# A four-bit quantizer rewritten with one rounding constant per element, half of its magnitude step on ScalarE

## The chip, the cores and the metric

The kernel runs on the eight cores of one Trainium2 chip. Each core takes one of the eight sequences of 2048 tokens and does all four layers on it; the cores exchange nothing. The metric is device time of the slowest core, in microseconds. In the names of the profile PE is the matrix engine (TensorE), DVE is VectorE, ACT is ScalarE, POOL is GpSimd and SP is SyncE, which here only issues transfers.

## The reference, cut to what matters

The model has four layers with a residual around each: a linear-attention layer ("attention A"), a feed-forward layer (FFN), softmax attention ("attention B") and the same FFN with the same weights once more. Before every product of an FFN both operands are rounded to a four-bit grid, in blocks of 16 values that share a scale:

```python
def fp4_quant_dequant(x):
    xb = x.reshape(shape[:-1] + (shape[-1] // BLOCK, BLOCK))     # BLOCK = 16
    scale = jnp.max(jnp.abs(xb), axis=-1, keepdims=True) / 6.0
    scale = jnp.maximum(scale, jnp.float32(1e-12))
    xn = xb / scale
    idx = jnp.searchsorted(_MID, jnp.abs(xn))   # _MID 0.25 0.75 1.25 1.75 2.5 3.5 5
    q = _GRID[idx] * jnp.sign(xn) * scale       # _GRID 0 .5 1 1.5 2 3 4 6
    return q.reshape(shape)

def fp4_linear(x, w):
    return jnp.einsum('bsk,nk->bsn', fp4_quant_dequant(x), fp4_quant_dequant(w))

gate = fp4_linear(x, w_gate)          # 1024 -> 2816
y = fp4_linear(x, w_up)
h = jax.nn.silu(gate) * y
return fp4_linear(h, w_down)          # 2816 -> 1024
```

So three things are quantized: the normalized input of an FFN (1024 values a token), its hidden layer (2816 values a token), and the three weight matrices, once.

## The kernel before, in words

The order of the work is written out by hand. `Em` keeps one list of instructions for each engine, and an instruction waits on semaphores for the counts that the code names. Each engine runs its list strictly in order, so an instruction that waits holds up all that stands behind it on its engine. Every VectorE, ScalarE and GpSimd instruction also waits for the one before it on the same engine.

**Attention A** (`attn_a`, 16 chunks of 128 tokens). A chunk begins with 24 products (line 745) and three maskings on VectorE (line 756); then come six rounds of products (lines 772 and 783), two casts on ScalarE (lines 793 and 799), a product (line 807) and an addition on VectorE (line 816); then a last product (826), the state update, the output product (917) and the residual (557). The stages of the next chunk are dealt into these rounds one by one by `ef`.

**Weight preparation** is woven into attention A. The three weight matrices are cut into 68 tasks of 128 rows by 1024 (60 of them) or 768 columns (8). A task is: load from memory on POOL's queue (`_prep_S1`), quantize on VectorE (`_quant_ov_ops`), eight or six transposing transfers on SP's queue (`_prep_batch`), and two stores on POOL's queue (`_prep_store`). There are two staging buffers: task i and task i + 2 use the same one, which holds the loaded block, then the working values, then the transposed result. So the load of task i + 2 waits for the store of task i, and the first VectorE instruction of task i + 2 waits for that load. `_enqueue_task` puts the pieces of a task into a queue in the order: quantizer instructions of task i, transposes of i, store of i - 1, load of i + 1. Each call of `v`, the function that emits a VectorE instruction of attention A, first takes one piece from the queue, and `bg_fill(k)` takes k more. A piece is taken whether it is ready or not. What is left when attention A ends is emitted by `prep_drain` at the head of the first FFN, or by the instructions of the layer norm ahead of it.

**FFN** (`ffn`, four groups of four token tiles, in both FFNs). For a group: `emit_xq` normalizes and quantizes the input, two tiles at a time as one piece of 2048 columns; the gate and up products run in six steps over the hidden columns (lines 1068 and 1072), with Silu on ScalarE (1080) and a multiplication on VectorE (1087); `hquant` quantizes the hidden layer, one tile of 2816 columns at a time, and has TensorE transpose the result. The order in a group is: gate and up, `hquant` of tiles 0 and 1, `down_pass` (the down product, line 1022) of tiles 0 and 1, `hquant` of tiles 2 and 3, residual of the first pair, `down_pass` of the second pair, `emit_xq` of the next group, residual of the second pair. In TensorE's list the transposes of `hquant` of tile 2 stand behind the first down product, and those of `emit_xq` behind the second.

**The quantizer** (`quant_tile` for the FFNs, `_quant_ov_ops` for the weights) has 20 VectorE instructions: the largest magnitude of each block (line 1122 or 1417), four short ones on the block columns, then clear the sign, scale, six instructions that fold the value piecewise into a uniform grid, two that round by adding and taking away a constant, five that unfold it and multiply by the scale, and two that put the sign back. In the FFNs all of them run on VectorE one behind the other.

Of the kernel before, what the change touches and what calls it, by code (L numbers as in the profile page):

```python
# [16 lines left out]
D = 1024  # L17
# [6 lines left out]
LN_EPS = 1e-5  # L24
ENGINES = ("tensor", "vector", "scalar", "gpsimd", "sync")
# [241 lines left out]
class Builder:  # L267
# [665 lines left out]
    def ffn(self, first):  # L933
# [37 lines left out]
        xn_pair = BC[:, 11264:15360].bitcast(F32)  # L971
        xq_pair = BC[:, 15360:17408]

        def emit_xq(grp, guard):
            tiles = list(range(grp * 4, grp * 4 + 4))
            for pi in range(2):
# [3 lines left out]
                self.quant_tile(xn_pair, xq_pair, 2048, src_f32=True)  # L980
# [125 lines left out]
    def quant_tile(self, src, dst, F, src_f32=False, sbase=None, eng="vector",  # L1106
                   qc=None):
        nb = F // 16
        ST, c0 = sbase if sbase is not None else (self.BA, 2816)
        f32A = ST[:, c0:c0 + 2 * F].bitcast(F32)  # L1110
        f32B = ST[:, c0 + 2 * F:c0 + 4 * F].bitcast(F32)
        rB = ST[:, c0 + 2 * F:c0 + 3 * F]
        d1B = ST[:, c0 + 3 * F:c0 + 4 * F]
        d2B = ST[:, c0:c0 + F]
        magB = ST[:, c0 + F:c0 + 2 * F]
        habs = ST[:, c0 + 3 * F:c0 + 4 * F]
        QC = qc if qc is not None else self.QCOL
# [677 lines left out]
```

How the kernel before makes its waits and increments, by code:

```python
        def fn(e, out=out, in_=in_):  # L81
            e.dma_start(out=out, in_=in_).then_inc(h, 16)
# [33 lines left out]
    def wait(self, eng, token):  # L116
        q, val = token
        assert q is self
        if val <= self.waited[eng]:
            return
        self.waited[eng] = val
        self.em.q[eng].append(lambda e, h=self.h, val=val: e.wait_ge(h, val))
# [15 lines left out]
    def emit(self, eng, fn, inc=False):  # L138
        self.ninstr += 1
        if eng in self.AUTOSYNC:
            prev = self.cnt[eng]
            sem = self.sem[eng]
            if prev > self.waited[eng].get(eng, 0):
                self.waited[eng][eng] = prev
                self.q[eng].append(lambda e, sem=sem, prev=prev: e.wait_ge(sem, prev))
                self.ninstr += 1
            inc = True
        if inc:
            self.cnt[eng] += 1
            sem = self.sem[eng]
            def wrapped(e, fn=fn, sem=sem):
                fn(e).then_inc(sem, 1)
            self.q[eng].append(wrapped)
        else:
            self.q[eng].append(fn)
        return (eng, self.cnt[eng])
# [4 lines left out]
    def wait(self, eng, token):  # L162
        if token is None:
            return
        src, val = token
        if isinstance(src, DmaQ):
            src.wait(eng, token)
            return
        if val <= 0:
            return
        if val <= self.waited[eng].get(src, 0):
            return
        self.waited[eng][src] = val
        sem = self.sem[src]
        self.q[eng].append(lambda e, sem=sem, val=val: e.wait_ge(sem, val))
```

## Time and profile before

| | |
|---|---|
| three runs | 6381.56 us median, 6380.68 to 6484.81 us |
| the profiled execution | span 6370.8 us on the slowest core; 6343.7 us on the fastest |
| busy shares of the span | DVE 62%, PE 43%, ACT 17%, POOL 3% |
| chain that ended last, by engine | DVE 51%, PE 25%, DMA 8%, issue 6%, ACT 6% |

The page gives no time of the profiled execution besides its span; the median of the runs is 10.8 us more than the span.

The stages lie in the span like this: loading and constants up to 268 us, attention A to 2024.6 us, layer norm and the rest of the weight preparation to 2107.8 us, the first FFN to 3522 us, attention B to 4918 us, layer norm and the second FFN to the end. How to read such a profile: busy shares are averages over stages of very different kinds, so each stage is read by itself, and the question there is whose end the others wait for.

### The profile page before, as it was taken

How to read it: one execution, taken by the hardware profiler on the slowest of the kernel's cores; microseconds unless marked ns; L12 is line 12 of the kernel's file. 1: busy time of each engine (PE TensorE's matmuls, PEld its weight loads, DVE VectorE, ACT ScalarE, POOL GpSimd, SP SyncE). 2: the span in 40 equal slices, each digit the busy share in tenths (PEclk: the TensorE clock that was granted, in tenths of full speed). 3: DMA queues.
4: the chain of work that ended last, by engine and by line, in shares of the span. 5: the costliest groups of instructions: out<-in, count | busy, mean ns of one | idle time of the engine just before them, and what ended most of it. 6: DMA issues, size and time to landing. Idle time of an engine off the chain costs nothing.

```text
span 6370.8 us, 48089 instructions; the slowest of 8 cores (6343.7 to 6370.8 us)
## 1 busy us (share of the span) xinstructions
PE 2735.9 (43%) x14344; PEld 1353.2 (21%) x14344; DVE 3957.6 (62%) x4225; ACT 1098.4 (17%) x1327; POOL 203.1 (3%) x296
## 2 busy tenths in 40 slices
PE   0133333333333233435353467766776424434343
PEld 0022222222221111212121222222222212212121
DVE  0477877777776567483837455446455475665845
ACT  0222222122122000000000136601663000000000
POOL 0001111110110000000000000000000000000000
PEclk9955565555555667767676789978898767766776
DMA  7011111111111112122221000010001112121223
GB/s 127 19 38 40 40 40 40 40 40 34 39 38 32 50 55 75 55 81 65 81 65 53 28 7 1 1 40 14 1 1 47 53 48 89 56 71 45 75 65 121
DMA packets 278305, 303.93 MB, mean 48 GB/s; under 512 B 98202, under 2 KB 213658, under 8 KB 277794
## 3 DMA queue, kind: packets, MB, share of 16 engines
q1 hardware_dynamic: 258242, 236.33, 12.5%
q0 software_dynamic: 19808, 64.53, 4.3%
q8 instruction: 121, 1.98, 0.1%
q14 instruction: 134, 1.10, 0.1%
HBM read 266.15 MB, written 38.27 MB: 48 GB/s over the span
## 4 chain that ended last, share of the span: by engine, by line
DVE 51%; PE 25%; DMA 8%; issue 6%; ACT 6%; SPq 2%; DVEq 1%; another core or an unknown queue 0%; ACTq 0%; PEldq 0%; POOL 0%; POOLq 0%; PEld 0%
PE PS L1068 5%; PE PS L1072 5%; DVE bigB L1690 3%; DMA bigB<-wuT_scr 3%; ACT med L1667 3%; PE PS L322 2%; PE PS L1623 2%; DVE bigA L1172 2%; DVE bigA L1189 2%; DVE bigA L1176 2%; DVE bigA L1187 2%; DVE qcol L1122 2%; DVE bigB L816 2%; PE PS L1638 2%; DMA bigA<-wdT_scr 2%
## 5 line engine op out<-in xcount | busy, mean ns | idle before, releaser
L1667 ACT ACTIVATE med<-PS 128x1024 bf16<-128x1024 f32 x512 | 524.6, 1025 | 755.0 <-PE PS L1638 595.8
L1087 DVE TENSOR_TENSOR bigC<-PS,bigB 128x512 bf16<-128x512 f32 (+1 forms) x192 | 124.3, 647 | 760.4 <-ACT bigB L1080 757.7
L1080 ACT ACTIVATE bigB<-PS 128x512 bf16<-128x512 f32 (+1 forms) x192 | 107.9, 562 | 2169.6 <-PE PS L1072 2169.5
L322 PE MATMUL PS<-c_eye,bigA 128*128 128x128 bf16 (+1 forms) x1120 | 121.6, 282 | 802.2 <-DVE bigA L1203 340.9
L1638 PE MATMUL PS<-med 128*128 128x512 bf16 x1024 | 321.5, 406 | 182.3 <-ACT med L1667 115.6
L1068 PE MATMUL PS<-bigB,med 128*128 128x512 bf16 (+1 forms) x768 | 288.3, 387 | 203.5 <-DMA bigB<-wuT_scr 203.5
L1022 PE MATMUL PS<-bigA,bigB 128*128 128x512 bf16 x944 | 265.8, 412 | 116.4 <-DMA bigA<-wdT_scr 84.0
L322 PE MATMUL PS<-c_eye,bigB 128*128 128x128 bf16 (+1 forms) x608 | 59.5, 270 | 593.4 <-DVE bigB L1203 590.8
L1068 PE MATMUL PS<-med 128*128 128x512 bf16 x768 | 300.0, 391 | 17.8 <-DVE xres L557 15.7
L1072 PE MATMUL PS<-med 128*128 128x512 bf16 x768 | 299.1, 389 | 0.0
L1072 PE MATMUL PS<-bigB,med 128*128 128x512 bf16 (+1 forms) x768 | 287.0, 386 | 0.0
L322 PEld LDWEIGHTS PS<-c_eye,bigA 128*128 128x128 bf16 (+1 forms) x1120 | 98.0, 130 | 827.7 <-issue 827.7
L322 PE MATMUL PS<-c_eye,bigC 128*128 128x128 bf16 x384 | 40.8, 284 | 491.7 <-DVE bigC L1203 427.5
L772 PE MATMUL PS<-bigB 128*128 128x128 bf16 x768 | 97.1, 306 | 336.2 <-DVE bigB L816 322.0
L1557 PE MATMUL PS<-med,bigC 128*128 128x512 bf16 x768 | 185.9, 399 | 64.2 <-DMA med<-qkv_scr 27.5
L1690 DVE RECIPROCAL bigB<-bigB 1x1024 f32<-1x1024 f32 x32 | 209.3, 6541 | 3.3
L793 ACT CAST bigB<-PS 128x1024 bf16<-128x1024 f32 x96 | 97.2, 1013 | 620.7 <-PE PS L783 518.8
L329 DVE COPY med<-PS 64x1024 bf16<-64x1024 bf16 (+1 forms) x96 | 65.8, 686 | 198.5 <-PE PS L322 191.1
L807 PE MATMUL PS<-bigB 128*128 128x128 bf16 x768 | 97.0, 305 | 214.0 <-ACT bigB L799 193.2
L322 PEld LDWEIGHTS PS<-c_eye,bigB 128*128 128x128 bf16 (+1 forms) x608 | 50.2, 128 | 601.0 <-issue 601.0
L1623 PE MATMUL PS<-med,bigA 128*65 128x512 bf16 x512 | 165.1, 406 | 14.9 <-ACT med L1667 14.4
L1683 DVE CAST bigA<-PS 64x1024 bf16<-64x1024 f32 x32 | 38.9, 1217 | 211.7 <-PE PS L1623 210.2
(209 smaller groups left out, 6268.8 us busy)
## 6 DMA issues: line engine op xcount, KB each, us to landing
bigA<-wdT_scr SPq DMA_DIRECT2D x236, 256.0 KB, 2.8
bigB<-wdT_scr SPq DMA_DIRECT2D x116, 256.0 KB, 2.9
med<-wgT_scr SPq DMA_DIRECT2D x24, 1024.0 KB, 10.3
med<-wuT_scr SPq DMA_DIRECT2D x24, 1024.0 KB, 11.7
bigB<-wgT_scr SPq DMA_DIRECT2D x16, 1024.0 KB, 5.5
bigB<-wuT_scr SPq DMA_DIRECT2D x16, 1024.0 KB, 8.1
bigC<-wg POOLq DMA_DIRECT2D x44, 256.0 KB, 3.0
bigC<-wu POOLq DMA_DIRECT2D x44, 256.0 KB, 3.1
```

The costliest lines, as they stand in the source:

```text
L322: self.t(lambda t, sap=sap, i=i: t.transpose(self.bankb(bank)[0:prow, i * 128:(i + 1) * 128], sap, self.CST["eye128"][:]), inc=(i == n - 1))
L816: self.v(lambda v: v.tensor_tensor(out=Bm, in0=pairf(6), in1=Bm, op=ALU.add), inc=True)
L1022: t.matmul(self.bankf(2 * li + half), hqT_g(i)[:, kc * 128:(kc + 1) * 128], slot[:, half * 512:(half + 1) * 512], start=(kc == 0), stop=(k ...
L1068: t.matmul(self.bankf(bkg, ncols), xqT(kc, i), wsl[:, kc * ncols:(kc + 1) * ncols], start=(kc == 0), stop=(kc == 7)))
L1072: t.matmul(self.bankf(bku, ncols), xqT(kc, i), wsl[:, 4096 + kc * ncols:4096 + (kc + 1) * ncols], start=(kc == 0), stop=(kc == 7)),
L1122: self.v(lambda v_: v_.tensor_reduce(out=QC[:, 0:nb].rearrange("p (b o) -> p b o", o=1), in_=src3, axis=AX.X, op=ALU.max, apply_absolute_v ...
L1172: v(lambda v_: v_.scalar_tensor_tensor(out=f32B, in0=f32B, scalar=-0.75, in1=f32A, op0=ALU.mult, op1=ALU.add))
L1557: self.t(lambda t, bk=bk, kc=kc, n=n, wsl=wsl: t.matmul(self.bankf(bk), xnT(kc)[:, n * 128:(n + 1) * 128], wsl[:, kc * 512:(kc + 1) * 512] ...
L1623: self.t(lambda t, kt=kt, sub=sub, ptb=ptb, hh=hh: t.matmul(self.bankf(6 + sub)[0:65, :], vpk(kt, hh), ptb[:, sub * 512:(sub + 1) * 512], ...
L1638: t.matmul(self.bankf(sb + sub), kTh[:, kt * 128:(kt + 1) * 128], qTh[:, qtc * 1024 + sub * 512: qtc * 1024 + sub * 512 + 512], start=True ...
L1667: self.s(lambda s, sb=sb, ptb=ptb: s.activation(out=ptb, in_=self.PS[:, sb * 512:(sb + 2) * 512], func=AF.Exp, scale=0.125), inc=True)
L1690: self.v(lambda v: v.reciprocal(out=ZR, in_=ZR))
```

## The change

One quantizer takes the place of the other at all three of its uses. Instead of folding the value into a uniform grid, it adds a constant that depends on the value's size to the scaled value and takes it away again, so that floating-point addition itself rounds to the step of the grid that holds there.

In the FFNs `quant_duo` splits the piece in two halves (two tiles of 1024 in `emit_xq`, two halves of 1408 columns in `hquant`). Each half has seven VectorE instructions: block maximum, two short ones on the block columns, the scaling, and three that round and multiply by the scale. The magnitude that the rounding needs is formed by one ScalarE instruction (`Abs` with a scale) for each half. VectorE does the first four instructions of both halves, and then the last three of both.

For the weights `_quant_ov_ops` has nine VectorE instructions and none on ScalarE; `Abs` is replaced there by a mask of the exponent bits. The scaling and the sum are done in place in the staging buffer.

```diff
+GRID_M = 1.5 * 2 ** 22
+GRID_S = float(2 ** 22)
+GRID_MIN = float(2 ** 22 + 2 ** 15)
...
         def emit_xq(grp, guard):
...
-                self.quant_tile(xn_pair, xq_pair, 2048, src_f32=True)
+                self.quant_duo([xn_t(0), xn_t(1)], [xq_t(0), xq_t(1)], D)
...
         def hquant(i, n):
...
-            self.quant_tile(hgrp(i), hq_t(p), II)
+            HF = II // 2
+            self.quant_duo([hgrp(i)[:, 0:HF], hgrp(i)[:, HF:II]],
+                           [hq_t(p)[:, 0:HF], hq_t(p)[:, HF:II]], HF)
...
+    def quant_duo(self, srcs, dsts, F):
...
+        for k in range(2):
+            xs, mg, amax, ninv, nsc = piece[k]
+            src = srcs[k]
+            self.v(lambda v, src=src, amax=amax: v.tensor_reduce(
+                out=per(amax), in_=blk(src), axis=AX.X, op=ALU.max,
+                apply_absolute_value=True))
+            self.v(lambda v, nsc=nsc, amax=amax: v.tensor_scalar(
+                out=nsc, in0=amax, scalar1=6e-12, scalar2=-1.0 / 6.0,
+                op0=ALU.max, op1=ALU.mult))
+            self.v(lambda v, nsc=nsc, ninv=ninv: v.reciprocal(out=ninv, in_=nsc))
+            self.v(lambda v, src=src, xs=xs, ninv=ninv: v.tensor_tensor(
+                out=blk(xs), in0=blk(src), in1=spread(ninv), op=ALU.mult), inc=True)
+            self.w8("scalar", self.em.tok("vector"))
+            self.s(lambda s, xs=xs, mg=mg: s.activation(
+                out=mg, in_=xs, func=AF.Abs, scale=GRID_S), inc=True)
+            tok_mg.append(self.em.tok("scalar"))
+        for k in range(2):
...
+            self.w8("vector", tok_mg[k])
+            self.v(lambda v, xs=xs, mg=mg: v.scalar_tensor_tensor(
+                out=xs, in0=mg, scalar=GRID_MIN, in1=xs, op0=ALU.max, op1=ALU.add))
+            self.v(lambda v, xs=xs, mg=mg: v.scalar_tensor_tensor(
+                out=mg, in0=mg, scalar=GRID_MIN, in1=xs, op0=ALU.max,
+                op1=ALU.subtract))
+            self.v(lambda v, mg=mg, dst=dst, nsc=nsc: v.scalar_tensor_tensor(
+                out=blk(dst), in0=blk(mg), scalar=-1.0, in1=spread(nsc),
+                op0=ALU.mult, op1=ALU.mult), inc=True)
```

In `_quant_ov_ops`, behind the block columns:

```diff
+        ops.append(lambda: self.v(lambda v: v.tensor_tensor(
+            out=xs3, in0=xs3, in1=ninv3, op=ALU.mult)))
...
         ops.append(lambda: self.v(lambda v: v.tensor_scalar(
+            out=mg.bitcast(U16), in0=hi, scalar1=0x7F80, scalar2=None,
+            op0=ALU.bitwise_and)))
         ops.append(lambda: self.v(lambda v: v.tensor_scalar(
+            out=mg, in0=mg, scalar1=GRID_M, scalar2=GRID_M, op0=ALU.mult,
+            op1=ALU.max)))
+        ops.append(lambda: self.v(lambda v: v.tensor_tensor(
+            out=xs, in0=mg, in1=xs, op=ALU.add)))
+        ops.append(lambda: self.v(lambda v: v.tensor_tensor(
+            out=mg, in0=mg, in1=xs, op=ALU.subtract)))
...
+            self.v(lambda v: v.scalar_tensor_tensor(
+                out=dst.rearrange("p (b k) -> p b k", k=16),
+                in0=mg.rearrange("p (b k) -> p b k", k=16), scalar=-1.0, in1=nsc3,
+                op0=ALU.mult, op1=ALU.mult), inc=True)
```

VectorE's list in attention A, at the start of the second chunk (`masku` is its first masking; bigC holds the staged weights). Before:

```order
L1424 RECIPROCAL qcol<-qcol 128x64
L1426 TENSOR_SCALAR qcol<-qcol 128x64
L756 TENSOR_TENSOR bigB<-PS,masku 128x1024
L1429 TENSOR_SCALAR qcol<-qcol 128x64
L756 TENSOR_TENSOR bigB<-PS,maskl 128x1024
L1436 TENSOR_SCALAR med<-bigC 128x1024
L756 TENSOR_TENSOR bigB<-PS,maska 128x1024
L1440 TENSOR_SCALAR bigC<-bigC 128x1024
```

The same place with the change (the lines of attention A have numbers 3 higher there):

```order
L1316 TENSOR_TENSOR bigC<-bigC 128x1024
L1322 SCALAR_TENSOR_TENSOR bigC<-bigC,qcol 128x1024
L759 TENSOR_TENSOR bigB<-PS,masku 128x1024
L759 TENSOR_TENSOR bigB<-PS,maskl 128x1024
L1295 TENSOR_REDUCE qcol<-bigC 128x64
L759 TENSOR_TENSOR bigB<-PS,maska 128x1024
L1299 TENSOR_SCALAR qcol<-qcol 128x64
```

One piece of the queue still goes with each instruction of attention A, but a task now has 12 pieces (9 instructions, transposes, store, load) where it had 23. Counted through the whole list, a chunk holds about four tasks before and 7 or 8 now: 3 tasks lie ahead of the first masking, 62 between the first and the ninth, 3 between the ninth and the tenth, and none behind that. Before, tasks lie in all 16 chunks, and five begin after the last chunk's first masking.

VectorE's list in an FFN, one `hquant` with the change (bigC is the hidden layer, bigA scratch and result):

```order
L1137 TENSOR_REDUCE qcol<-bigC 128x88
L1140 TENSOR_SCALAR qcol<-qcol 128x88
L1143 RECIPROCAL qcol<-qcol 128x88
L1144 TENSOR_TENSOR bigA<-bigC,qcol 128x1408
L1154 SCALAR_TENSOR_TENSOR bigA<-bigA 128x1408
L1156 SCALAR_TENSOR_TENSOR bigA<-bigA 128x1408
L1159 SCALAR_TENSOR_TENSOR bigA<-bigA,qcol 128x1408
```

Each of these stands there twice, the first four for both halves ahead of the last three for both: 14 rows where 20 rows of 2816 columns were. ScalarE's list at the first group of the first FFN (516 to 537 are the layer norm, 1083 is Silu), where only Silu stood behind the layer norm before:

```order
L516 ACTIVATE bigA,stat<-xres 128x1024 x16
L534 ACTIVATE stat<-stat 128x16
L537 ACTIVATE stat<-stat 128x16
L1147 ACTIVATE bigA<-bigA 128x1024 x4
L1083 ACTIVATE bigB<-PS 128x512 x20
L1083 ACTIVATE bigB<-PS 128x256 x4
L1147 ACTIVATE bigA<-bigA 128x1408 x8
```

`Abs` (1147) stands there for the two pieces of the input ahead of a group, 4 of 1024 columns, and for the hidden layer behind its Silu, 8 of 1408. Nothing else moves: the lists of TensorE, GpSimd and SyncE hold the same instructions in the same order.

## Rows read from the trace of the kernel before

**Rows 1.** Windows: stretch, length, busy time and instructions per engine, PEclk, DMA.

```profile
310.40:1949.80 1639.40, 563.74 (x4320) 391.67 (x4320) 1272.17 (x1678) 343.95 (x405) 173.42 (x245) 0.57 0.15 39
2024.60:2107.80 83.20, 0.00 (x0) 0.00 (x0) 41.72 (x67) 18.84 (x34) 8.29 (x12) 0.50 0.12 31
4917.60:4940.80 23.20, 0.00 (x0) 0.00 (x0) 1.20 (x9) 18.84 (x34) 0.00 (x0) 0.52 0.28 90
2292.60:2372.40 79.80, 5.33 (x44) 4.38 (x44) 71.70 (x47) 0.00 (x0) 0.00 (x0) 0.51 0.00 0
2372.40:2403.60 31.20, 22.99 (x88) 7.68 (x88) 29.41 (x18) 0.00 (x0) 0.00 (x0) 0.95 0.56 169
2455.10:2487.60 32.50, 24.71 (x92) 8.21 (x93) 28.09 (x22) 0.00 (x0) 0.00 (x0) 0.91 0.58 171
2455.10:2525.20 70.10, 27.46 (x121) 10.57 (x122) 60.53 (x53) 0.00 (x0) 0.00 (x0) 0.72 0.34 101
```

**Rows 2.** Source line 756: instructions, shortest, median, longest ns, first and last start.

```profile
L756 DVE TENSOR_TENSOR bigB<-PS,masku x16: 1224/1225/1226, 310.4 to 1949.8; 128x1024 bf16<-128x1024 f32 x16
```

**Rows 3.** Timeline of TensorE and VectorE, the chunk that starts at 1844 us.

```profile
1871.23 1.01 PE L772 MATMUL PS<-bigB 128*128 128x128 bf16 x8 [1.97 <-DVE bigB L816]
...
1875.50 1.01 PE L807 MATMUL PS<-bigB 128*128 128x128 bf16 x8 [2.40 <-ACT bigB L799]
...
1877.48 1.23 DVE L816 TENSOR_TENSOR bigB<-PS,bigB 128x1024 bf16<-128x1024 f32 x1
...
1915.80 1.01 PE L826 MATMUL PS<-bigB,bigA 128*128 128x128 bf16 x8 [2.79 <-DVE bigB L816]
...
1943.23 0.61 PE L745 MATMUL PS<-bigB 128*128 128x128 bf16 x8 [1.66 <-DVE xres L557]
```

**Rows 4.** Timeline of VectorE, first FFN: start, length, instruction, idle time before.

```profile
2109.67 2.29 DVE L1122 TENSOR_REDUCE qcol<-bigC 128x128 f32<-128x2048 f32 x1
...
2137.02 1.23 DVE L1203 TENSOR_TENSOR bigC<-bigC,bigA 128x2048 uint16<-128x2048 uint16 x1
...
2292.66 3.09 DVE L1122 TENSOR_REDUCE qcol<-bigC 128x176 f32<-128x2816 bf16 x1
...
2326.92 1.63 DVE L1203 TENSOR_TENSOR bigA<-bigA 128x2816 uint16<-128x2816 uint16 x1
...
2332.67 3.09 DVE L1122 TENSOR_REDUCE qcol<-bigC 128x176 f32<-128x2816 bf16 x1
```

**Rows 5.** Lines by form, VectorE: busy, mean ns; idle time before, with releasers.

```profile
L1443 DVE TENSOR_TENSOR bigC<-bigC,qcol 128x1024 f32<-128x1024 f32 x60 | 73.5, 1226 | 16.2 <-PE PS L807 6.9 <-PE PS L703 2.2 <-PE PS L917 1.3
...
L1471 DVE SCALAR_TENSOR_TENSOR bigC<-bigC,qcol 128x1024 bf16<-128x1024 bf16 x60 | 73.5, 1225 | 12.7 <-PE PS L807 3.8 <-PE PS L703 3.0
...
L1417 DVE TENSOR_REDUCE qcol<-bigC 128x64 f32<-128x1024 f32 x60 | 73.2, 1220 | 13.8 <-PE PS L703 4.3 <-PE PS L807 2.3 <-DMA bigC<-wd 1.3
...
L1436 DVE TENSOR_SCALAR bigC<-bigC 128x1024 uint16<-128x1024 uint16 x23 | 16.2, 704 | 4.7 <-PE PS L703 2.3
...
L1424 DVE RECIPROCAL qcol<-qcol 128x64 f32<-128x64 f32 x60 | 33.2, 553 | 16.7 <-PE PS L807 6.3 <-PE PS L703 4.5
...
L1461 DVE TENSOR_SCALAR bigC<-bigC 128x1024 bf16<-128x1024 bf16 x60 | 25.9, 432 | 12.9 <-PE PS L703 4.8 <-PE PS L807 2.0
...
L1421 DVE TENSOR_SCALAR qcol<-qcol 128x64 f32<-128x64 f32 x60 | 12.2, 203 | 21.0 <-ACT bigC L637 5.8 <-PE PS L807 4.9 <-PE PS L703 3.7
```

**Rows 6.** Lines by form, ScalarE, layer norm of all stages.

```profile
L513 ACT ACTIVATE bigA<-xres 128x1024 f32<-128x1024 f32 x64 | 67.7, 1057 | 341.2 <-DVE stat L508 310.9 <-DVE stat L504 24.9
```

**Rows 7.** Timeline of all engines, a weight task that ends at 1809 us.

```profile
1809.11 0.69 DVE L1477 TENSOR_TENSOR med<-med,bigC 128x1024 uint16<-128x1024 uint16 x1
...
1810.03 10.42 SPq L111 DMA_TRANSPOSE bigC<-med  x8
...
1825.15 1.28 POOL L82 DMA_DIRECT2D bigC<-wd  x2 [2.26 <-DMA wdT_scr<-bigC]
```

**Rows 8.** Transfers: issues by line, KB each, median us from issue to landing.

```profile
bigC<-wd POOLq DMA_DIRECT2D x32, 256.0 KB, 3.1
```

More of the change, by code:

```diff
@@ new lines, in quant_duo, with blk @@
+        ST = self.BA
+        piece = []
+        for k in range(2):
+            c0 = 2816 + k * 3 * F
+            xs = ST[:, c0:c0 + 2 * F].bitcast(F32)
+            mg = ST[:, c0 + 2 * F:c0 + 3 * F]
+            q0 = k * 264
+            amax = self.QCOL[:, q0:q0 + nb]
+            ninv = self.QCOL[:, q0 + 88:q0 + 88 + nb]
+            nsc = self.QCOL[:, q0 + 176:q0 + 176 + nb]
+            piece.append((xs, mg, amax, ninv, nsc))
+        def blk(ap):
+            return ap.rearrange("p (b k) -> p b k", k=16)
@@ new lines, in per, with spread @@
+        def per(ap):
+            return ap.rearrange("p (b o) -> p b o", o=1)
+        def spread(ap):
+            return per(ap).broadcast_to((128, nb, 16))
+        tok_mg = []
+        for k in range(2):
[14 more added lines that the diff above has]
+            tok_mg.append(self.em.tok("scalar"))
@@ new lines, in quant_duo @@
+        for k in range(2):
+            xs, mg, amax, ninv, nsc = piece[k]
+            dst = dsts[k]
+            self.w8("vector", tok_mg[k])
[7 more added lines that the diff above has]
+                op0=ALU.mult, op1=ALU.mult), inc=True)
@@ L1421, in _quant_ov_ops @@
         ops.append(lambda: self.v(lambda v: v.tensor_scalar(
-            out=QC[:, 0:nb], in0=QC[:, 0:nb], scalar1=6e-12, scalar2=None,
-            op0=ALU.max)))
+            out=QC[:, 352:352 + nb], in0=QC[:, 0:nb], scalar1=6e-12,
+            scalar2=-1.0 / 6.0, op0=ALU.max, op1=ALU.mult)))
         ops.append(lambda: self.v(lambda v: v.reciprocal(
-            out=QC[:, 176:176 + nb], in_=QC[:, 0:nb])))
+            out=QC[:, 176:176 + nb], in_=QC[:, 352:352 + nb])))
+        ops.append(lambda: self.v(lambda v: v.tensor_tensor(
+            out=xs3, in0=xs3, in1=ninv3, op=ALU.mult)))
@@ L1426, in _quant_ov_ops @@
+        hi = xs.bitcast(U16).rearrange("p (k two) -> p k two", two=2)[:, :, 1:2] \
+            .rearrange("p k o -> p (k o)")
         ops.append(lambda: self.v(lambda v: v.tensor_scalar(
-            out=QC[:, 176:176 + nb], in0=QC[:, 176:176 + nb], scalar1=12.0,
-            scalar2=None, op0=ALU.mult)))
+            out=mg.bitcast(U16), in0=hi, scalar1=0x7F80, scalar2=None,
+            op0=ALU.bitwise_and)))
         ops.append(lambda: self.v(lambda v: v.tensor_scalar(
-            out=QC[:, 352:352 + nb], in0=QC[:, 0:nb], scalar1=1.0 / 12.0,
@@ L1431, in _quant_ov_ops, with last @@
[L1431 to L1433 removed]
+            out=mg, in0=mg, scalar1=GRID_M, scalar2=GRID_M, op0=ALU.mult,
[4 more added lines that the diff above has]
+            out=mg, in0=mg, in1=xs, op=ALU.subtract)))
+        def last():
             for tk in self._ptok.get(("t", i - 3), []):
                 self.w8("vector", tk)
[L1436 to L1438 removed]
```

234 lines of the change are left out of this document (6 added, 228 removed).

## The prediction

> **What bounds the kernel now.** I read the windows first. In attention A VectorE is busy for 1272 of 1639 us [rows 1]; with about 0.1 us between two of its 1678 instructions, some 13 us a chunk are left in which it truly waits (the 0.1 is what an FFN's stretch leaves: 79.8 - 71.7 over 47 instructions, a few of which wait for TensorE [rows 1]). The 16 first maskings [rows 2] put a chunk at 1639.4 / 15 = 109.3 us. The chain through TensorE and ScalarE does not set that pace: in a round of the chunk at 1844 us the product ends at 1876.51, and the addition that waits for it starts at 1877.48, behind weight work [rows 3]. In an FFN the stretch of two hidden-layer quantizers is VectorE alone (71.7 of 79.8 us, TensorE 5.3), and the next two outlast the down product beside them, 31.2 us [rows 1]. So the quantizer lies on the path nearly everywhere it stands, and the question is what comes next when it is shorter.
>
> **The change in the FFNs.** One hidden-layer quantizer takes 2292.66 to 2328.55, 35.9 us, and the next begins 40.0 us after its start, the rest being transposes and copies [rows 4]. Now: a two-tensor instruction takes 1.22 us for 1024 columns [rows 5], the reduction 3.09 for 2816 [rows 4], so one of 1408 takes 1.22 + 384 x 1.87 / 1792 = 1.62. Reduction, scaling and three fused ones for each half are 5 x 1.62; a short one 0.2 and a reciprocal of 88 blocks at most 0.55 x 88 / 64 = 0.76 [rows 5]. That is 9.06 for a half, 18.1 for both, and 1.5 for 14 gaps: 19.6 us, 16.3 less. Input quantizer: 28.6 us before (2109.67 to 2138.25 [rows 4]); now twice 4 x 1.22 + 1.23 + 0.20 + 0.55 = 6.9, and 1.5 of gaps: 15.2, so 13.4 less.
>
> ScalarE's `Abs` is costed at nothing. ScalarE reads 1024 columns in 1.06 us [rows 6], so about 1.4 for 1408. The first half's runs under the 4.2 us of the second half's first four instructions, the second's under the 4.9 us of the first half's last three. ScalarE has nothing else to do there. If that cover failed, 64 x 1.4 + 32 x 1.06 = 124 us would come back. The Trainium skill speaks against this move: "ScalarE: Activation LUTs", Rules for kernel authors, sends cheap functions such as relu, max and mul to VectorE, which it calls up to about three times faster per element in bf16. By that rule, with `Abs` counted at its full length, the sum would lose those 124 us; by the rows here it loses none, since the slower engine works beside the other half.
>
> What of this lies on the path, for a group: quantizers 0 and 1 wholly, 2 x 16.3 = 32.6. Quantizers 2 and 3 took 79.8 as well; now the transposes of tile 2 come only behind the down product, so it is 31.2 + 4.1 + 19.6 + 4.1 = 59.0, a saving of 20.8: **TensorE's down product is late next**. The input quantizer of the next group stands beside the second down product: 70.1 us before, of which 37.6 come after that product [rows 1]. The first half now hides under it, the second shortens these 37.6 to 24.2; 13.4 saved, in three groups of four. The first group's input is bare: 26.8. One FFN: 26.8 + 4 x (32.6 + 20.8) + 3 x 13.4 = 281; both: **-561 us**.
>
> **The change in attention A.** A task's nine instructions are 1.22 + 0.20 + 0.55 + 0.70 + 0.43 + 4 x 1.23 = 8.0 us [rows 5], 8.9 with gaps. But VectorE's list now has 62 tasks in the first eight chunks, 7.75 in each instead of about four, so its weight work in such a chunk, 7.75 x 8.9 = 69 us, stays what it was: 1272 / 15 = 85 us and 11 of gaps, less 28 for attention A's own 28 instructions (counted in the list, most at 1.22 or 0.69), are 68. What is new is a wait. Task i ends at 1809.80; its transposes hold SP's queue until 1820.45; its stores follow on POOL's, and the loads of task i + 2 go out from 1825.15 to 1826.43 [rows 7] and land 3.1 us after issue [rows 8]. From the second issue, about 1825.8, that is 1828.9: **19.1 us from the end of a task to the data of the next but one**. Before, a whole task of some 17 us and its neighbours lay in between, and a load ended only 1.3 us of waiting ahead of a task's first instruction in the whole run [rows 5]. Now VectorE reaches that task after about one task period and stands, and all of attention A's instructions behind it stand too.
>
> The period follows from the loop: two tasks take 19.1 plus the length of one. That length is 8.9, plus 2.5 instructions of attention A inside it at 1.0 (my count from the list), plus about 1 us as its part of the 13 that it waits for TensorE in a chunk: 12.4. So (19.1 + 12.4) / 2 = 15.75 us a task, 122 us a chunk against 109.3. Eight chunks: +101.
>
> From the tenth chunk on there is no weight work. How long a bare chunk is no row shows. Above: TensorE's 563.7 / 15 = 38, ScalarE's 23 [rows 1] and VectorE's own 28 laid end to end, 88 us. Below: the chain. A round is 5.28 from first product to the end of the last [rows 3], an addition of 1.23 and two hand-overs between engines of about 0.15 (one to SP took 0.23, 1809.80 to 1810.03 [rows 7]): 6.8, and about 5.2 for the last, which has one cast less: 39. The stretch from the last product to the next chunk's third product set is 27.4 [rows 3], of which 2 us are weight work; from there, maskings, the sum, layer norm and its transposes are about 8. That is 72, my value, because the chain is what the order forces; it could be 65 if TensorE, at 0.57 of its clock here [rows 1], is granted more when it idles less. Six chunks: 6 x (72 - 109.3) = -224. The ninth has three tasks, 72 + 19 = 91: -18. The last, without the tasks in it: -10. Behind it 83.2 us pass until the FFN starts; the same seam ahead of the second FFN, where no weights remain, takes 23.2 [rows 1]: -60. Attention A and the seam: +101 - 18 - 224 - 10 - 60 = **-211**.
>
> **The sum.** 6370.8 - 561 - 211 = 5599 of span; the median stood 10.8 above the span: **5610 us**.
>
> **The rivals.** *The round trip does not bind* (0.16): VectorE's work is as before, so eight chunks stay at 109.3. For it: some tasks have many instructions of attention A between them. Against it: 19.1 is more than a period of 109.3 / 7.75 = 14.1. Time 5610 - 101 = 5509.
>
> *The round trip grows* (0.15): transfers twice as dense delay one another. SP's queue is held for 10.4 us a task [rows 7], two thirds of 15.75. At 25 us the period is 18.7, a chunk 145, and the time 5610 + 8 x 23 = 5794. Against it: two tasks fit behind each other on that queue.
>
> *ScalarE's half is not beside* (0.05), because each hand-over between the engines stands bare and the change doesn't do what it says: 5610 + 124 = 5734.
>
> *Slower than before* (0.02): the new two-tensor instructions mix bf16 and f32, and a mixed pair could run at a lower rate. They are 8 x 1.62 in 32 quantizers and 8 x 1.22 in 16, 573 us; in attention A's loop four of 1.22 make a task 4.9 longer at f = 2, a chunk 19, eight of them 152. The time is 5610 + 725 (f - 1): no change at f = 2.06, over 2% slower from f = 2.24. Taken at 2.4 it is 6625. Against it: the addition of line 816 mixes f32 and bf16 at 1.23 for 1024 [rows 3], the rate of pure ones.
>
> **How the numbers follow.** The forecast has 0.62. Its own bounds: bare chunk 65 to 88 is -46 to +106, the loop's own waits 0 to 2 us give -31 and +31, the FFN's -20 to +40. That makes 5500 to 5730; the first rival lies inside, and I reach up to 5760 for half of the second. 2% is about what a measurement can tell here; all but the last rival are 9% or more faster, and that one is split between no change and slower: faster 0.98, within 2% 0.01, slower 0.01.
>
> **What would show it.** Right: hidden-layer quantizers every 23 to 24 us in a group's first pair; VectorE idle 2 to 4 us for loads (wg, wu, wd) before the first instruction of most tasks; chunks near 120 us for eight, then near 72; no weight work behind the layer norm; first residual waiting behind TensorE. Wrong: waits on line 1147 by VectorE; two-tensor instructions of 1408 columns over 1.7 us; chunks of 109 or of 145 early on; bare chunks near 90. The forecast as a whole would be wrong if bare chunks were bound by something no VectorE work hides, or if the weight tasks took over 20 us each.

## The result, and the profile after

The changed kernel takes 5666.39 us (median of four runs, 5632.24 to 5788.20; the highest, with TensorE at a lower clock on four cores, is not in the ratio). Against the kernel before it is 0.8837, with an interval of 0.8755 to 0.8919. The forecast was 5610 us and its range held the result. Of the expectations below, those of e1 to e4 count from the medians, 6381 and 5666 us; later ones write 5634 for this kernel, which is 0.8837 of 6376 us, the time of the kernel before on the chip of the first experiments.

The profiled execution has a span of 5654.0 us (core 6), 716.8 less than before; the forecast was 772 less. Core 1, the slowest before, has 5624.0 now, 746.8 less. First the windows of core 6, with the columns of [rows 1]: the eight chunks with weight work, the ninth, six bare chunks, the last chunk with the seam, then in the first FFN quantizers 0 and 1, the first down product and what follows until the second, and last what follows the second down product.

```profile
313.20:1333.60 1020.40, 301.70 (x2288) 212.43 (x2304) 691.35 (x806) 183.36 (x216) 165.44 (x250) 0.56 0.24 63
1333.60:1420.20 86.60, 33.49 (x278) 24.51 (x280) 47.67 (x57) 22.92 (x27) 7.88 (x12) 0.60 0.15 37
1420.20:1843.50 423.30, 211.03 (x1716) 150.81 (x1728) 149.26 (x180) 137.51 (x162) 0.00 (x0) 0.64 0.00 1
...
1843.50:1927.70 84.20, 26.82 (x223) 20.90 (x224) 15.70 (x24) 35.48 (x53) 1.49 (x2) 0.58 0.09 28
...
2078.30:2127.00 48.70, 5.33 (x44) 4.52 (x46) 40.95 (x36) 5.89 (x5) 0.00 (x0) 0.55 0.00 0
2127.00:2158.20 31.20, 23.32 (x90) 7.86 (x91) 17.53 (x14) 2.75 (x2) 0.00 (x0) 0.94 0.61 170
2158.20:2188.00 29.80, 4.01 (x44) 3.36 (x43) 25.27 (x29) 2.75 (x2) 0.00 (x0) 0.61 0.06 17
...
2219.60:2243.80 24.20, 2.80 (x34) 2.52 (x32) 19.99 (x25) 2.11 (x2) 0.00 (x0) 0.56 0.17 57
```

Two things are to be seen. The stretch of quantizers 0 and 1 is 48.7 us where it was 79.8 [rows 1]. And eight chunks with weights take 1020.4 / 8 = 127.6 us each, longer than before, though VectorE is busy no more in them (691 us); six bare ones take 423.3 / 6 = 70.6. The same stretches of the kernel before, the first eight chunks, the ninth, the next six, the last with the seam:

```profile
310.40:1190.30 879.90, 300.72 (x2304) 209.15 (x2304) 689.35 (x896) 183.44 (x216) 93.57 (x132) 0.58 0.15 40
1190.30:1303.20 112.90, 38.82 (x288) 26.15 (x288) 86.36 (x112) 22.93 (x27) 11.82 (x16) 0.56 0.15 38
1303.20:1949.80 646.60, 224.20 (x1728) 156.38 (x1728) 496.45 (x670) 137.59 (x162) 68.02 (x97) 0.58 0.14 38
1949.80:2107.80 158.00, 29.04 (x216) 21.04 (x216) 93.75 (x135) 35.53 (x53) 16.54 (x23) 0.52 0.13 34
```

The next rows are VectorE's timeline in one hidden-layer quantizer, the counterpart of [rows 4].

```profile
2079.57 1.62 DVE L1137 TENSOR_REDUCE qcol<-bigC 128x88 f32<-128x1408 bf16 x1
...
2086.99 1.62 DVE L1144 TENSOR_TENSOR bigA<-bigC,qcol 128x1408 f32<-128x1408 bf16 x1
2088.72 1.62 DVE L1154 SCALAR_TENSOR_TENSOR bigA<-bigA 128x1408 f32<-128x1408 bf16 x1
...
2094.25 1.62 DVE L1154 SCALAR_TENSOR_TENSOR bigA<-bigA 128x1408 f32<-128x1408 bf16 x1 [0.46 <-DVE bigA L1159]
...
2097.71 1.62 DVE L1159 SCALAR_TENSOR_TENSOR bigA<-bigA,qcol 128x1408 bf16<-128x1408 bf16 x1
...
2103.25 1.62 DVE L1137 TENSOR_REDUCE qcol<-bigC 128x88 f32<-128x1408 bf16 x1
```

And ScalarE's timeline in the same stretch:

```profile
2084.19 1.38 ACT L1147 ACTIVATE bigA<-bigA 128x1408 bf16<-128x1408 f32 x1 [5.31 <-DVE bigA L1144]
2088.76 1.38 ACT L1147 ACTIVATE bigA<-bigA 128x1408 bf16<-128x1408 f32 x1 [3.19 <-DVE bigA L1144]
```

The quantizer takes 2079.57 to 2099.33, 19.8 us (forecast 19.6), and the next begins 23.7 after its start (23.7). Each `Abs` ends well before its half's first fused instruction: the first at 2085.57 for 2088.72, the second at 2090.14 for 2094.25. VectorE never waits for ScalarE there; over the whole run, all that ended a wait of the 96 first fused instructions (line 1154; idle time, times) is VectorE itself:

```profile
  DVE bigA L1159: 0.5, 1
```

In attention A the timeline of all engines shows the loop of the two staging buffers, the counterpart of [rows 7] (line 1322 ends a task, 1295 begins one):

```profile
840.05 1.23 DVE L1322 SCALAR_TENSOR_TENSOR bigC<-bigC,qcol 128x1024 bf16<-128x1024 bf16 x1
...
841.84 10.12 SPq L114 DMA_TRANSPOSE bigC<-bigC  x8
...
856.66 1.10 POOL L85 DMA_DIRECT2D bigC<-wu  x2 [2.26 <-DMA wuT_scr<-bigC]
...
858.58 1.23 DVE L1322 SCALAR_TENSOR_TENSOR bigB<-bigC,qcol 128x1024 bf16<-128x1024 bf16 x1
...
860.05 10.03 SPq L114 DMA_TRANSPOSE bigC<-bigB  x8
860.80 1.22 DVE L1295 TENSOR_REDUCE qcol<-bigC 128x64 f32<-128x1024 f32 x1 [0.99 <-DMA bigC<-wu]
...
871.60 1.23 DVE L1322 SCALAR_TENSOR_TENSOR med<-bigC,qcol 128x1024 bf16<-128x1024 bf16 x1
...
875.80 1.10 POOL L85 DMA_DIRECT2D bigC<-wu  x2 [3.29 <-DMA wuT_scr<-bigC]
...
879.97 1.22 DVE L1295 TENSOR_REDUCE qcol<-bigC 128x64 f32<-128x1024 f32 x1 [5.00 <-DMA bigC<-wu]
...
888.00 1.10 POOL L85 DMA_DIRECT2D bigC<-wu  x2 [2.26 <-DMA wuT_scr<-bigC]
...
895.81 1.22 DVE L1295 TENSOR_REDUCE qcol<-bigC 128x64 f32<-128x1024 f32 x1
```

A task ends at 841.28; transposes, stores and loads follow, and the next but one starts at 860.80, 19.5 us later. After the one that ends at 859.81 the next but one starts at 879.97, 20.2 later. VectorE stands 0.99 and 5.00 us for the load's landing. After the one that ends at 872.83 it starts at 895.81, 23.0 later, and there VectorE doesn't wait: the data had come. The view of a task's first instruction in the eight loaded chunks gives the waits that a load ended (us, times); for loads the 60 larger tasks had 1.3 us before [rows 5]:

```profile
L1295 DVE TENSOR_REDUCE qcol<-bigC x62: 953/1220/1222, 331.4 to 1326.3; 128x64 f32<-128x1024 f32 x55, 128x48 f32<-128x768 f32 x7
...
  DMA bigC<-wu: 69.6, 13
  DMA bigC<-wd: 45.1, 10
  DMA bigC<-wg: 44.7, 10
```

So a load ended the wait before 33 of the 62 tasks, 159.4 us in all.

### The profile page after: what moved, and what is told of

It is laid out like the page before. It is cut to its first block, busy times and chain, and to the rows that moved or that the text cites. A ratio compares the mean times of both kernels' runs of the same rounds, so it can differ in the third digit from the quotient of the medians.

```text
span 5654.0 us, 46208 instructions; the slowest of 8 cores (5594.7 to 5654.0 us)
## 1 busy us (share of the span) xinstructions
PE 2737.5 (48%) x14150; PEld 1356.2 (24%) x14344; DVE 2784.5 (49%) x3189; ACT 1219.6 (22%) x1423; POOL 190.5 (3%) x296
## 4 chain that ended last, share of the span: by engine, by line
DVE 33%; PE 31%; DMA 14%; ACT 7%; issue 7%; SPq 6%; DVEq 1%; another core or an unknown queue 0%; POOL 0%; ACTq 0%; PEldq 0%; POOLq 0%; PEld 0%
PE PS L1075 6%; PE PS L1071 6%; SPq L114 4%; PE PS L1025 4%; DVE bigB L1536 3%; DMA bigB<-wuT_scr 3%; ACT med L1513 3%; DMA bigA<-wdT_scr 3%; PE PS L1469 2%; PE PS L325 2%; PE PS L1484 2%; DMA bigB<-wdT_scr 2%; DVE bigA L1144 2%; DVE bigA L1154 2%; DVE bigA L1156 2%
## 5 line engine op out<-in xcount | busy, mean ns | idle before, releaser
L1513 ACT ACTIVATE med<-PS 128x1024 bf16<-128x1024 f32 x512 | 524.3, 1024 | 757.5 <-PE PS L1484 601.4
L1147 ACT ACTIVATE bigA<-bigA 128x1408 bf16<-128x1408 f32 (+1 forms) x96 | 122.0, 1270 | 1055.5 <-DVE bigA L1144 1055.5
L819 DVE TENSOR_TENSOR bigB<-PS,bigB 128x1024 bf16<-128x1024 f32 x96 | 117.6, 1225 | 210.4 <-PE PS L810 204.7
L1484 PEld LDWEIGHTS PS<-med 128*128 128x128 bf16 x1024 | 86.1, 101 | 376.1 <-issue 330.9
## 6 DMA issues: line engine op xcount, KB each, us to landing
med<-wuT_scr SPq DMA_DIRECT2D x24, 1024.0 KB, 11.8
```

What stands on the lines that cost most here:

```text
L819: self.v(lambda v: v.tensor_tensor(out=Bm, in0=pairf(6), in1=Bm, op=ALU.add), inc=True)
L1147: self.s(lambda s, xs=xs, mg=mg: s.activation(out=mg, in_=xs, func=AF.Abs, scale=GRID_S), inc=True)
L1484: t.matmul(self.bankf(sb + sub), kTh[:, kt * 128:(kt + 1) * 128], qTh[:, qtc * 1024 + sub * 512: qtc * 1024 + sub * 512 + 512], start=True ...
L1513: self.s(lambda s, sb=sb, ptb=ptb: s.activation(out=ptb, in_=self.PS[:, sb * 512:(sb + 2) * 512], func=AF.Exp, scale=0.125), inc=True)
```

## The experiments

**The two parts apart.** e1 keeps the old weight quantizer, e2 the old FFN quantizer.

```diff
 e1, on the changed kernel:   _quant_ov_ops of the kernel before
 e2, on the kernel before:    _quant_ov_ops of the changed kernel
```

> The FFNs have the new quantizer, the weight tasks of attention A the old one. Forecast's theory (the two parts add, each on its own path): between the first layer norms of the FFNs and what follows them the change took 287 and 251 us in the profiled runs, so 6381 - 538 = 5843 us; chunks of attention A at 109 us as before. Rival (the FFN's gain comes in part from the weight path, by shorter waits for the last transposed weights or a clock that the shorter attention A leaves behind): less than 480 us are gained, 5900 us or more.

> The weight tasks of attention A have the new quantizer, the FFNs the old one. Forecast's theory: attention A and the seam behind it gained 181 us in the profiled runs, so 6381 - 181 = 6200 us, with eight chunks at 125 to 129 us and six at 70 to 72. Rival (the weight tasks only gave room to FFN work, and what attention A lost early it would not win back alone): 6300 us or more.

e1: 5817.94 us, 0.9117 of before (0.9091 to 0.9142). e2: 6191.66 us, 0.9703 (0.9680 to 0.9726). They save 8.8 and 3.0 per cent, 11.8 together; the whole change saves 11.6, give or take 0.8. The parts add, as far as this can tell; both rivals fall. In e2 the windows of core 3 repeat the changed kernel's chunks (eight, then six):

```profile
313.00:1333.30 1020.30, 313.88 (x2304) 215.25 (x2304) 691.31 (x807) 183.38 (x216) 166.21 (x250) 0.55 0.24 63
1421.20:1843.70 422.50, 213.51 (x1728) 150.95 (x1729) 149.21 (x181) 137.53 (x162) 0.00 (x0) 0.64 0.00 1
```

**The round trip.** e3 lets the transposed weights land in columns of their own, so that a load waits for VectorE alone.

```diff
 _ptrp:       -stg0 = 10240 + (i % 2) * 2048; BC[:, stg0:stg0 + F]
              +BC[:, 15360:16384]
 _prep_S1:    -wait = stores of task i - 2
              +wait = last VectorE instruction of task i - 2
 _prep_batch: +each half waits for the same half's store of task i - 1
 _enqueue_task: +store of i - 1 in the middle of task i, load of i + 2 at its end
```

> The changed kernel, but the transposed weights land in a buffer of their own (1024 columns that the new quantizer no longer uses), so the load of task i + 2 waits for task i's last VectorE instruction alone, not for its transposes and stores. Forecast's theory (the round trip of the two staging buffers sets the pace of the first eight chunks): the waits of VectorE for loads ahead of a task, 179 us in all, go; the loaded chunk falls from 127.6 us to what VectorE's work makes it, 109 to 113 us; 5666 - 8 x 16 = about 5540 us (5510 to 5560). Rival (the loop is not the limit, VectorE's other waits for TensorE and for transposes take over): chunk stays above 122 us, 5620 to 5670 us.

5473.15 us, 0.8582 (0.8553 to 0.8611). That is 37 us under the range written down, which counted 16 us a chunk from 5666. The first row below is the window of the first eight chunks (core 0): 109.3 us each, with the same 690 us of VectorE work. The other rows are the view of a task's first instruction, over the whole run, and all that ended its waits (us, times); no load is among them.

```profile
312.30:1186.40 874.10, 293.03 (x2288) 207.18 (x2304) 690.35 (x806) 183.25 (x216) 164.22 (x250) 0.58 0.29 74
```

```profile
L1297 DVE TENSOR_REDUCE qcol<-bigC x68: 952/1219/1222, 268.1 to 1221.6; 128x64 f32<-128x1024 f32 x60, 128x48 f32<-128x768 f32 x8
...
  PE PS L810: 7.0, 3
  PE PS L706: 4.7, 2
  DVE med L1324: 0.5, 1
```

So the loop was the limit: without it a chunk is 18.3 us shorter, 109.3 us. That this is the forecast's first rival to the tenth is chance, since the list is not that of before. The edit also moved the pieces for store and load within a task; what the whole edit gives where hardly a wait for loads is left, e10 shows below: some 2 us a chunk. The eight chunks gave 146 us where 128 were expected; the whole, 2.55 per cent of 6376 or 163 us, agrees with 146 within the intervals.

**Where the tasks stand.** e4 spreads the tasks over all chunks by empty pieces. e10 does so with e3's buffer.

```diff
 _enqueue_task:  for k, op in enumerate(pieces):
                     queue.append(op)
+                    if k < 10: queue.append(lambda: None)
```

> The changed kernel with ten empty pieces among the twelve of each weight task, so that the 68 tasks are spread over all 16 chunks of attention A (4.25 a chunk) and not over the first eight and a half. Forecast's theory: two tasks then lie 20 us or more apart, the round trip of 19 us is covered, and a chunk of 70.6 us of chain takes a part of the tasks' 4.25 x 8.9 = 38 us beside it: about 85 us a chunk, 16 x 85 = 1360 against 8 x 127.6 + 87 + 6 x 70.6 = 1531 now, so about 5500 us (5440 to 5580). Rival (the weight work stands on the chain wherever it is put, since the chunk's own VectorE instructions queue behind it): 70.6 + 38 = 108 us a chunk, 1735 us, so about 5870 us.

> The kernel with ten empty pieces per weight task, which took 5433 us, and in addition the transposed weights in a buffer of their own. Forecast's theory (once tasks lie 20 us apart the two-buffer round trip is covered, and the waits for loads were down to 5 us in all): nothing more is gained, 5433 us, 5410 to 5455. Rival (the buffer gave its 160 us by something else than the wait, such as fewer transfers in each other's way): some of it is gained here too, under 5380 us.

e4: 5433.11 us, 0.8507 (0.8475 to 0.8539), 7 us under the range written down, which again counts from 5666. A chunk takes 89.2 us where 85 were expected, and the rival's 108 is out. Of the tasks' 38 us some 19 hide beside the chunk's chain. e10: 5400.16 us, 0.8409 (0.8348 to 0.8471), 10 us under the expected range and 20 above the rival's. It ran on another chip, where the kernel before took 6396 to 6461 us; on the scale of 6376 its ratio would be 5362, so the run doesn't decide between theory and rival. The load waits were 5 us in all in e4 and can't have given this; but the store's piece moved to the middle of a task as well, which shifts all later pieces against the chunk, and chunks went from 89.2 to 87.2. What did it isn't settled.

e8 and e9 take e3's buffer and issue pieces at the fills alone, none at attention A's own instructions; e9 adds three empty pieces a task.

```diff
-self._iv_k = 1
+self._iv_k = 0
 e9, _enqueue_task:  +for k in (9, 6, 3): ops.insert(k, lambda: None)
```

> The changed kernel with the transposed weights in a buffer of their own, and with weight pieces issued only at the chunk's fixed places ahead of a wait for TensorE (the fills), none at each of attention A's own VectorE instructions; 5.5 tasks a chunk, so the last of the weights come in the thirteenth chunk. Theory (what is left of the chunk's length above the bare 70.6 us is weight pieces queued ahead of instructions that TensorE waits for; put into the gaps of a round they are free): 77 us is VectorE's own sum (25 + 5.5 x 8.9 + gaps), I expect 80 to 86 a chunk, 12.3 x 83 + 3.2 x 71 = 1250 against 1340 when spread evenly, and a seam of 148 again: about 5310 us. Rival (where in the chunk a piece stands makes no difference): 70.6 + 18.4 x 5.5 / 4.25 = 94 us a chunk, 12.3 x 94 + 3.2 x 71 = 1380, about 5440 us.

> The kernel with weight pieces in the gaps alone and a transposed buffer of its own, but three empty pieces more per task, so 4.4 tasks a chunk over 15 chunks and not 5.5 over 12. With 5.5 tasks a chunk took 89 us against 70.6 bare, while VectorE was busy 76 per cent. Theory (the gaps of a chunk hold some four tasks, and what goes beyond is paid in full): VectorE's own sum is 25 + 4.4 x 8.9 = 64 us and a chunk takes 75 to 80; 15 x 78 = 1170 against 1279 from the first masking to the last, less some 25 us for a seam with weight work at its end: 5354 - 109 + 25 = about 5270 us. Rival (each task costs 3.3 us of chunk however few there are): 70.6 + 4.4 x 3.3 = 85 us a chunk, 15 x 85 = 1278, so 5355 to 5380 us.

e8: 5353.74 us, 0.8402 (0.8341 to 0.8462). e9: 5335.28 us, 0.8311 (0.8228 to 0.8394). One window of each run follows: chunks 2 to 15 of e4 and of e10, e8's twelve loaded chunks, e9's fifteen.

```profile
394.30:1643.70 1249.40, 531.98 (x4032) 371.01 (x4032) 816.14 (x959) 320.69 (x378) 159.27 (x240) 0.58 0.19 50
```

```profile
390.40:1611.10 1220.70, 513.96 (x4032) 357.32 (x4032) 815.36 (x959) 321.16 (x378) 158.51 (x240) 0.60 0.19 50
```

```profile
297.80:1365.10 1067.30, 447.98 (x3456) 308.24 (x3456) 816.24 (x955) 275.06 (x324) 174.78 (x263) 0.59 0.25 64
```

```profile
299.40:1543.80 1244.40, 549.33 (x4320) 383.00 (x4320) 890.82 (x1044) 344.11 (x405) 174.29 (x263) 0.60 0.21 55
```

A chunk takes 89.2, 87.2, 88.9 and 83.0 us. In e8 it carries 5.5 tasks in little more than e10, with the same buffer, needs for 4.3, so the place of a piece matters: e8's rival (94) falls, its theory (80 to 86 a chunk, 5310 us) was too good. The clearest pair is e9 and e10, of one chip, one buffer and nearly one number of tasks a chunk (4.4 and 4.3): 4 us a chunk and 65 us in all lie between them. From 70.6 bare, 5.5 tasks cost 18.3 us, 4.4 cost 12.4, that is 3.3 and 2.8 a task. e9's 83.0 lies between its theory, gaps that hold four tasks (78), and its rival, an even price (85), and so does its time. VectorE is busy 72 per cent of e9's chunks, and its long waits, from the list of waits of a stretch of 1106 us (total, times, longest), are for TensorE's products: of the rounds (810), of the next chunk's stages (706), of the output (920):

```profile
DVE bigB L819 <- PE PS L810: 106.6, 43, 5.5
DVE bigA L713 <- PE PS L706: 92.3, 26, 4.7
DVE bigB L557 <- PE PS L920: 31.6, 24, 2.9
```

**ScalarE's part in the FFNs.** e5 runs the halves one behind the other; e6 forms the constant on VectorE.

```diff
 e5  tok_mg.append(self.em.tok("scalar"))
-    for k in range(2):          # second loop over the halves dropped:
-        xs, mg, ... = piece[k]  # its body joins the first
 e6 -s.activation(out=mg, in_=xs, func=AF.Abs, scale=GRID_S)
    +v.tensor_scalar(out=mg, in0=hi(xs), 0x7F80, bitwise_and)
    +v.tensor_scalar(out=mg, in0=mg, GRID_M, GRID_M, op0=mult, op1=max)
     (the fused instructions behind them take mg as it is)
```

> The changed kernel, but in the FFNs each half goes through all its steps before the other half starts, so VectorE waits for ScalarE's Abs every time. Forecast's theory (the Abs is hidden only by the other half's instructions): quantizer 0, 1 and 3 of each group and the second half of an input's get bare, 3 x 2 x 1.4 x 8 = 67 us for the hidden layer and some 20 for the inputs, and two hand-overs at each: 5634 + 90 to 125, about 5740 us. Rival (the order of the halves covers nothing that something else doesn't cover): under 5660 us.

> The changed kernel, but in the FFNs the grid constant is formed on VectorE, by the weight tasks' two instructions (exponent bits of the upper half, then product and maximum), and ScalarE has no part. Forecast's theory (ScalarE's part is beside VectorE's and costs nothing): the two take 0.70 and 0.43 us for 1024 columns, 0.96 and 0.59 for 1408, so 1.75 us a half with gaps, 1.33 for an input; on the path in all quantizers but the one beside a down product, 2 x (24 x 1.75 + 10 x 1.33) = 110 us: about 5745 us (5710 to 5765). Rival (cheap operations belong on VectorE, and the hand-overs to ScalarE cost as much as they save): 5600 to 5660 us.

e5: 5728.86 us, 0.8987 (0.8923 to 0.9052). e6: 5747.60 us, 0.8998 (0.8944 to 0.9053). Both lie where the theory put them, some 100 us above 5634. That difference of ratios is uncertain by some two thirds of itself; the stretches in the table of the next section give 93 and 99 us. In e5 the first fused instruction now waits in 94 of 96 cases (the view of its line: idle time, times), 1.61 us for an `Abs` of 1.38 or 1.06 and its hand-overs:

```profile
  ACT bigA L1147: 151.7, 94
```

In e6 VectorE's two instructions take 0.893 + 0.527 = 1.42 us for 1408 columns (lines by form), as long as ScalarE's one:

```profile
L1148 DVE TENSOR_SCALAR bigA<-bigA 128x1408 uint16<-128x1408 uint16 x64 | 57.2, 893 | 6.7
...
L1151 DVE TENSOR_SCALAR bigA<-bigA 128x1408 bf16<-128x1408 bf16 x64 | 33.7, 527 | 6.8
```

So it is the cover that makes the `Abs` free: without it the move to ScalarE gains nothing on the two VectorE instructions. The Trainium skill, "ScalarE: Activation LUTs", Rules for kernel authors, sends `relu`, `max`, `min`, `add` and `mul` to VectorE; `Abs` is not in its list. Applied to this step the rule does not pay: e6 does the step on VectorE and is some 100 us slower.

e11 tries the same move in the weight tasks, on e3's kernel.

```diff
-mg = bitwise_and(hi(xs), 0x7F80); mg = max(mg * GRID_M, GRID_M)   (VectorE)
+mg = Abs(xs * GRID_S)                                             (ScalarE)
```

> The kernel with the transposed weights in a buffer of their own (5473 us), and the weight tasks too form their grid constant by ScalarE's Abs: one instruction on ScalarE for the two of 0.70 and 0.43 us on VectorE. Theory (the Abs costs nothing only where other work of the same list covers it): here the next piece often follows at once and VectorE stands 1.70 us, the wait that the halves in turn showed, against the 1.33 saved, and ScalarE's casts of the chunk queue behind the Abs: no gain, 5460 to 5530 us. Rival (it is the amount of VectorE work that counts): 62 tasks x 1.33 = 82 us less, about 5390 us.

5555.42 us, 0.8644 (0.8571 to 0.8718), no faster than e3's 0.8582. The time is 25 us above the expected range, on the chip of e10; on the scale of 6376 us the ratio would be 5511. The rival's 5390, a ratio of 0.845, is out. The profile has a lower mean clock than e3's (0.706 and 0.750 on the slowest core), so its chunk of 938.3 / 8 = 117.3 us isn't compared; in the lines by form of its first eight chunks the wait for the `Abs` is 67.3 us, most of the 58 tasks x 1.33 = 77 us that were to be saved:

```profile
L1318 DVE SCALAR_TENSOR_TENSOR bigC<-bigC 128x1024 f32<-128x1024 bf16 x58 | 71.1, 1226 | 99.0 <-ACT bigC L1311 67.3 <-PE PS L810 19.2 <-PE PS L920 7.5
```

That the casts queue behind the `Abs` as well was argued, not shown.

**The down product.** e7 gives quantizers 2 and 3 of each group back to the old code.

```diff
 hquant:  +if n % 4 < 2:
              self.quant_duo(...)
          +else:
          +    self.quant_tile(hgrp(i), hq_t(p), II)
```

> The changed kernel, but quantizers 2 and 3 of each group, which stand beside the first down product, are the old ones. Forecast's theory (behind them the down product is late next, so they gave 20.8 us a group and not 2 x 16.3 = 32.6): 8 x 20.8 = 166 us come back, about 5800 us. Rival 1 (they gave their whole length): 8 x 32.6 = 261, 5895 us. Rival 2 (they were hidden beside the down product before): 5640 to 5660 us.

5803.98 us, 0.9113 (0.9035 to 0.9191): the theory's 5800; rival 1 (5895) and rival 2 (under 5660) fall. The stretch of quantizers 0 and 1 stays (the table below), and the one from the first down product to the second is again 82.9 us in a window of core 6:

```profile
2753.20:2836.10 82.90, 29.41 (x133) 12.10 (x134) 74.41 (x55) 0.00 (x0) 0.00 (x0) 0.69 0.24 70
```

## Why the prediction was right, and where it was off

In the FFNs every term stood. The table has the mean over all groups of a profiled run, from the first and last products of each stretch, in us.

| stretch | before | forecast | after | e5 | e6 | e7 |
|---|---|---|---|---|---|---|
| last gate-up product to first down product | 81.1 | 48.5 | 48.5 | 54.6 | 54.7 | 48.2 |
| first down product to second | 82.7 | 61.9 | 61.4 | 64.0 | 65.2 | 82.6 |
| second down product to next gate-up | 70.6 | 57.2 | 57.4 | 59.7 | 58.9 | 56.5 |
| first layer norm to first gate-up | 66.9 | 40.1 | 40.3 | 45.2 | 45.4 | 40.0 |

- **The quantizer on the path** (-32.6 a group): measured 81.1 - 48.5 = 32.6.
- **The down product late next** (-20.8 and not -32.6): 21.3, and e7 shows it by taking it back. The sign that the prediction named, a first residual that waits behind TensorE, did not come: in the first group VectorE's wait stood ahead of it, at the copy of the transposes (line 332), 12.9 us.
- **The input quantizer beside the second down product** (-13.4 and -26.8): 13.2 and 26.6.
- **`Abs` at nothing**: no first fused instruction waited for it; e5 and e6 put a price on the cover, some 100 us, against 124 in the rival.

With these the FFNs gain 8 x (32.6 + 21.3) + 6 x 13.2 + 2 x 26.6 = 564 us (forecast 561), and e1 has 558 in its medians. The profiled run of the changed kernel shows 538, because its eight gate-up stretches took 906 us on core 6 and not 883 as before; the last section has rows of them. These 23 us and the 28 that follow are most of the 55 by which the span missed the forecast.

In attention A the mechanism was right and one term too small. The measured column is from the windows of both kernels in the section on the result:

| part | forecast | measured |
|---|---|---|
| first eight chunks | +101 | 1020.4 - 879.9 = +140.5 |
| ninth chunk | -18 | 86.6 - 112.9 = -26 |
| six bare chunks | -224 | 423.3 - 646.6 = -223 |
| last chunk and seam | -70 | 84.2 - 158.0 = -74 |
| sum | -211 | -183 |

**The term that came out too small is the loop's period.** The forecast had 15.75 us a task; 1020.4 / 62 = 16.5 were measured. The round trip, read from one task as 19.1 us, was right: over the 62 tasks of the loaded chunks the data landed 18.9 us after the end of the task but one before (mean from the trace's landings; 15.8 to 20.9). A task is 11.9 us long where 12.4 was taken. What the forecast put at nothing is the time that landed data waits for VectorE. It let VectorE stand before every task until the data came, but it stood before only 33 of 62, 4.8 us each, and then started 0.2 us after the landing. The other 29 it reached 3.4 us after the landing in the mean, with other instructions of its list ahead, as in the row at 895.81. Over all tasks that is 1.7 us, and (18.9 + 1.7 + 11.9) / 2 = 16.3 us a task gives 126 a chunk; measured are 127.6, forecast 122. The sign that the prediction gave, 2 to 4 us of idle time before most tasks, thus came out as 4.8 before half of them.

The prediction's own bounds (-46, -31, -20 and +106, +31, +40) add up to 5513 and 5787 us and not to the 5500 and 5730 that it states; the result lies inside either.

Of the rivals, "the round trip does not bind" is what e3 makes true, and it shows its price, 146 us over eight chunks. "It grows" is out: transfers twice as dense as before took 18.9 us and not 25. "Not beside" is e5. The mixed pairs ran at the rate of a pure f32 pair, 1.62 us for 1408 columns and 1.23 for 1024. Where the prediction says "the rate of pure ones", pure means f32: a two-tensor instruction on 16-bit values alone took 1.63 us for 2816 columns [rows 4], about half as long a column.

## What to carry to other kernels

A shorter instruction list moves work together in time: ask what was hidden behind the old length, here a load, and price its loop (end of a task, transposes, stores, load) before the gain is counted. Where the engine that waits on such a loop has other work in the same list, add to the loop the time by which that engine comes late to data that lie ready; here it was 1.7 us a task. The change was worth 717 us of span and 11.6 per cent by the runs; using columns that it had made free and moving the same work into the gaps gave some 5 per cent more, with no instruction of the quantizer changed.

## What the runs showed of the hardware

TensorE's granted clock differed between cores in the same stretch of the program. The windows are the third gate-up stretch of the second FFN and a part within it, in the changed kernel, first on core 6, then on core 1:

```profile
5074.60:5195.50 120.90, 95.93 (x377) 42.49 (x382) 16.06 (x27) 13.09 (x23) 0.00 (x0) 0.75 0.27 85
5104.00:5137.00 33.00, 30.78 (x116) 12.62 (x116) 5.54 (x8) 4.78 (x8) 0.00 (x0) 0.81 0.04 9
```

```profile
5071.10:5180.60 109.50, 85.07 (x384) 40.03 (x384) 16.44 (x27) 13.10 (x23) 0.00 (x0) 0.86 0.30 94
5102.00:5128.00 26.00, 24.01 (x112) 10.68 (x109) 5.53 (x8) 4.78 (x8) 0.00 (x0) 1.00 0.02 4
```

The same products take 11.4 us more on core 6. It is not that TensorE stays longer at 1.2 GHz there: the trace's records of the clock have 32 us of the stretch at that level on core 6 and 30 on core 1. The rest is at 2.4 GHz on core 1, and for the greater part at 0.81 of it on core 6. In this execution such records stand on cores 4 to 7 and on none of cores 0 to 3, and the profile of the kernel before has none on any core. The four cores of the second die so had the lower mean clock (0.734 to 0.737, the others 0.745 to 0.749). On core 6 the last three gate-up stretches took 112.9, 120.9 and 123.5 us, the five before them 109.2 to 110.3. Why the lower level was granted isn't settled. In the quantizer's own stretch nothing of it is seen, 48.4 to 48.7 us in all eight groups, since VectorE sets its length.
